# Coefficient products on half of the array in a two-layer graph network kernel

## The diff under test

A coefficient product takes the 64 rows of `sel` and of `comp` that belong to its group, and is placed on that half of the array's rows. Its output, its columns, its order and its waits stay.

```diff
                 k, g = divmod(n, STREAMS)
                 wait_step(pe, s, prod_ready, each=SLOTS, lag=1, more=C_FREE[n])
-                pe.matmul(bank[C_BANK[n]][:, :], sel[:, (g % 2) * KCH + k, :], comp[:, s.slot(2), g // 2, :],
-                          start=True, stop=True).then_inc(coef_done, 1)
+                o = 64 * (g % 2)
+                pe.matmul(bank[C_BANK[n]][:, :], sel[o:o + 64, (g % 2) * KCH + k, :],
+                          comp[o:o + 64, s.slot(2), g // 2, :], start=True, stop=True,
+                          tile_position=(o, 0)).then_inc(coef_done, 1)
```

## The program it belongs to

```python
x = h[src]; y = h[dst]                       # (212500, 32)
c = w_comp[etype]                            # (212500, 16), 86 edge types
xb = jnp.einsum('ei,bio->ebo', x, weight)    # 16 bases of 32 x 32
msg = jnp.einsum('eb,ebo->eo', c, xb)
a = jnp.tanh(jax.nn.relu(jnp.sum(x_hat * y_hat, axis=-1) / scale))
nei = jax.ops.segment_sum(a[:, None] * msg, dst, num_segments=N)
```

## Baseline

| | |
|---|---|
| measured time | 4432.94 us, median of 3 (4431.62 to 4434.5) |
| profiled execution | 4431.75 us, span 4430.0 us |
| TensorE matmul busy | 3804.0 us (86%), 21023 matmuls |
| VectorE busy | 2779.5 us (63%) |
| ScalarE busy | 914.5 us (21%) |
| GpSimd busy | 3288.4 us (74%) |
| the coefficient products | 1664, busy 588.1 us, 384 ns each |
| the multiplications by them | 1664 on VectorE, busy 1082.7 us, 682 ns each |
| from 2800 to 3200 us | TensorE 397.41, VectorE 346.29, GpSimd 303.71 us of 400; granted clock 1.00 |

### One profiled run, no edit

How to read it: one execution, slowest core, us unless ns; L and a number is a source line. 1 busy time by engine, 2 the same in 40 slices (tenths; PEclk the granted TensorE clock), 3 DMA queues, 4 the chain that set the end, 5 groups by cost and what they waited for, 6 DMA issues and landing times. The chain is left out here.

```text
span 4430.0 us, 70426 instructions
## 1 busy us (share of the span) xinstructions
PE 3804.0 (86%) x21023; PEld 1746.3 (39%) x21023; DVE 2779.5 (63%) x4460; ACT 914.5 (21%) x1615; POOL 3288.4 (74%) x3432
## 2 busy tenths in 40 slices
PE   5829999999999999981039999999999999999951
PEld 2415555555555554441013333333333333333321
DVE  5714444444444444435227888888888888888854
ACT  3501111111111111110012222222222222222211
POOL 7777777777777777767777777777777777777745
PEclk8969999999999999995569999999999999999975
DMA  8013333333333333323234555555555555555521
GB/s 330 14 46 99 95 89 91 95 92 94 94 90 91 94 92 85 88 62 61 40 80 133 142 143 139 139 138 142 142 142 139 138 139 143 142 142 139 139 54 32
DMA packets 412094, 485.93 MB, mean 110 GB/s; under 512 B 166723, under 2 KB 315616, under 8 KB 409824
## 3 DMA queue, kind: packets, MB, share of 16 engines
q1 hardware_dynamic: 270048, 240.88, 22.5%
q0 software_dynamic: 109696, 134.93, 13.3%
q10 hardware_dynamic: 32256, 109.07, 6.4%
HBM read 339.19 MB, written 145.33 MB: 109 GB/s over the span
## 5 line engine op out<-in xcount | busy, mean ns | idle before, releaser
L587 POOL DMA_INDIRECT xg<-h_dram,src_idx x1566 | 1504.2, 961 | 482.2 <-DMA xg<-h_dram,src_idx 446.2
L587 POOL DMA_INDIRECT xg<-in_x_dram,src_idx x1468 | 1398.7, 953 | 450.2 <-DMA xg<-in_x_dram,src_idx 414.2
L1050 DVE TENSOR_TENSOR late<-late,psum 128x512 f32<-128x512 f32 x1664 | 1082.7, 682 | 282.5 <-PE psum L1286 216.0
L1207 PE MATMUL psum<-late 128*128 128x448 bf16 x4116 | 827.3, 353 | 0.0
L1286 PE MATMUL psum<-comp,sel 128*128 128x512 bf16 x1664 | 588.1, 384 | 10.0 <-DVE late L1050 9.8
L1207 PEld LDWEIGHTS psum<-late 128*128 128x128 bf16 x4116 | 396.4, 98 | 443.4 <-issue 114.5
L971 DVE TENSOR_TENSOR_SCAN scan<-fresh,scan,psum 128x512 f32<-128x512 bf16 x103 | 131.9, 1280 | 675.5 <-PE psum L1250 675.5
L1295 PE MATMUL psum<-late,basis 128*32 128x512 f32 x3328 | 446.8, 609 | 0.0
L1360 PE MATMUL psum<-x,late 128*128 128x448 bf16 x1372 | 388.6, 353 | 0.0
L1286 PEld LDWEIGHTS psum<-comp,sel 128*128 128x128 bf16 x1664 | 153.6, 98 | 455.1 <-DVE late L1050 258.8
L732 ACT COPY late<-psum 128x512 f32<-128x512 f32 x416 | 234.0, 587 | 415.6 <-PE psum L1342 275.1
(11 more groups left out here) (151 smaller groups left out, 4454.6 us busy)
## 6 DMA issues: line engine op xcount, KB each, us to landing
sp_in<-spread SPq DMA_DIRECT2D x208, 256.0 KB, 3.2
late<-type_dram SPq DMA_DIRECT2D x104, 512.0 KB, 8.4
sum_rows<-early ACTq DMA_DIRECT2D x104, 512.0 KB
spread<-late ACTq DMA_DIRECT2D x16, 1664.0 KB
ea<-in_edge_t SPq DMA_DIRECT2D x104, 256.0 KB
keep<-keep_dram SPq DMA_DIRECT2D x832, 32.0 KB
max_rows<-out ACTq DMA_DIRECT2D x104, 256.0 KB, 2.1
xg<-h_dram,src_idx POOLq DMA_INDIRECT x1566
```

What stands on the lines that cost most here:

```text
L587: pool.indirect_dma_start(out=out, out_offset=None, in_=table, in_offset=bass.IndirectOffsetOnAxis(ap=index, axis=0), engine_sem=pool_issu ...
L1050: dve.tensor_tensor(prod[:, n % G_BUFS, :], x4[:, s.slot(2), g, :], bank[C_BANK[n]][:, :], ALU.mult).then_inc(prod_ready, 1)
L1207: last_ = pe.matmul(bank[8 - HOT + tile][:, 0:PICK * F], class_hot[:, s.slot(2), tile, c, :], x_parts[:, c, q, :], start=c == 0 and q == 0 ...
```

## Forecast, written ahead of the run

GpSimd was taken to pace layer 1's loop at 19.1 us a step. TensorE's added 1.05 us against 0.6 us of slack left about 0.4 us, over 104 steps 42 us: 4433 to 4475 us, range 4431 to 4560.

## On the chip

New time over old: 1.0147, so slower.

The changed kernel takes 4497.96 us (median of 6 runs, 4495.98 to 4499.67) against 4432.96 us before: a ratio of 1.0147, 95% interval 1.0134 to 1.0160. That is 65 us more.

A forecast was written before the change was run, and what follows sets the result against it.

The forecast's parts named there:

- A product on 64 rows is no shorter: Coefficient products, layer 1: a matmul streams its 512 columns however many rows it contracts, staying near 0.22 us start to start.
- A change of shape costs 0.10 to 0.12 us, and the half array is such a change: TensorE, layer 1: price carried over from products ahead of the column-tiled composition (0.32 us against 0.22) and the composition itself.
- Neighbours on opposite halves overlap, about 0.2 us for each of three pairs: Products 0 and 1, 6 and 7, 11 and 12 of each step overlap, worth about 0.6 us.
- GpSimd sets the step before the change, and TensorE after: Layer 1 message loop: GpSimd's row gathers pace it at 19.1 us a step; TensorE then sets the pace.
- 1.05 us of added work on TensorE, from 15 borders at 0.11 us less 0.6 us: TensorE, each layer 1 step: new shape changes cost 1.65 us, overlapping pairs give back 0.6 us, 1.05 us more.
- 0.6 us of slack: TensorE, each layer 1 step: room estimated from a few gaps like a product taking 0.40 us where 0.22 would do.
- What does not fit is about 0.4 us a step: Layer 1 loop: added TensorE work beyond its slack lengthens each of 104 steps by about 0.4 us, 42 us in all.
- Time off TensorE alone buys nothing: Layer 1 loop: GpSimd sets the pace and idles on gathers in flight, not on TensorE, so shortening TensorE alone gains nothing.

## Review

### Why the prediction was right, and where its sizes were off

The forecast was 4475 us within 4431 to 4560, slower with a chance of 0.60. The kernel took 4498 us against 4433. The main cause is the one named: the 64 x 128 placement makes TensorE change its tile shape at 15 borders a step between matmuls that had one shape before. That and the overlap of three pairs add 1.17 us of work to TensorE in a step that had about 0.55 us of room, so the step grew from 18.99 to 19.61 us, and 104 x 0.62 is 64 of the 65 us.

- *A product on 64 rows is no shorter.* Right. Alone among full-array matmuls it holds the next one off for 0.32 us, against 0.22 us with 128 rows.
- *A change of shape costs 0.10 to 0.12 us, and the half array is such a change.* Right as a mean: 0.10 us ahead of bfloat16 matmuls, 0.15 to 0.20 ahead of 32-bit ones. The trace before had no half-array matmul; the price was carried over from the column-tiled ones (0.32 us to the next start ahead of the composition). With every product on rows 0 to 63, so that the shape stays and the halves never change, a single product still cost 0.32 us and the kernel took 4560 us. With only the pairs on halves the single products went back to 0.21 us and the kernel to 4422 us. The Trainium skill, TensorEngine Tiling (Array Packing), under Key Properties, says that changing the tiling mode, and not just the tile, drains TensorE. The traces agree with it: two products on opposite halves, a change of tile alone, start together and take 0.32 us in all, and the change of mode costs.
- *Neighbours on opposite halves overlap, about 0.2 us for each of three pairs.* Right, 0.21 us each. Two products took 0.43 us to the next start before, and 0.32 us after with one change of shape in it. On one and the same half they took 0.53 us.
- *GpSimd sets the step before the change, and TensorE after.* Right. With 14 gathers a step in place of 15 the kernel before fell by 26 us (4406 us); the changed one stayed (4495 us) and GpSimd waited up to 2.2 us a step instead.
- *1.05 us of added work on TensorE, from 15 borders at 0.11 us less 0.6 us.* Too low. At a change of shape the weight load of the matmul behind it no longer runs beside the matmul ahead of it, so a border costs about the load that follows: 0.10 us at ten borders ahead of products and other bfloat16 matmuls, 0.15 us at four ahead of 32-bit turns, 0.20 us at the one ahead of the score sum. That is 1.80 us, less 0.63 us for the pairs, 1.17 us. The score sum, for one, takes 1.06 us to the next product where it took 0.86, with only 0.10 us of it for the border behind.
- *0.6 us of slack.* A little high. Two waits are gone after the change: 0.33 us for gathered rows ahead of the first turns, and 0.18 us (0.40 us for a product that needs 0.22) for a bank that ScalarE had to copy out. That is 0.51 us; 1.17 less the 0.62 us by which the step grew leaves 0.55, so 0.04 us is not placed. The two waits are of different kinds: with one gather a step less the first was gone from most steps and the second stayed at 0.40 us.
- *What does not fit is about 0.4 us a step.* This is where the sum fell short: 1.05 - 0.6 is 0.45, put as 0.4, and 0.62 us was measured. Each term was off by 0.05 to 0.12 us the same way, which makes 64 us out of 42.
- *Time off TensorE alone buys nothing.* Wrong in the small. The kernel with only the pairs on halves was 10 us faster than before the change (ratio 0.9978, 0.9968 to 0.9987). TensorE did not pay that directly: it stood idle for rows. The gathers were 9.5 us less busy, as a one-hot on VectorE fell 0.1 us earlier into one gather of each step, and that gather ended as much sooner.

Two things stay open. The shift of the one-hot was never made alone, so its share of the 10 us rests on the agreement of the two traces (0.10 us a step, 104 steps). And no run changed the length of a weight load alone, so that a border costs the load behind it is read from the traces, where the prices and the loads agree within 0.01 us.

### What to carry to other kernels

Halving the contraction of a matmul frees no time on TensorE; only a neighbour on the other half does, and the shape must pay for itself at both ends: each new border costs the weight load behind it (0.10 us for bfloat16, up to 0.20 us for 32-bit data here) against 0.21 us for each pair. All three pairs together gained 0.08 us a step. Count the borders in the order in which TensorE runs the matmuls, and use the half-array form for the neighbours that pair and not for those that stand alone among full-array work. Before adding work to an engine that is not the one setting the pace, add up its start-to-start gaps within one step: here TensorE's busy share of 99% hid about 0.55 us of room in 19, and the change asked for 1.17.

### What was not expected of the hardware

- A change of shape costs the weight load behind it, because in the traces that load no longer starts ahead of its matmul. Behind the same shape it started 0.21 us ahead (3011.38 for 3011.59) and cost nothing; behind another it starts with it (3014.15). So 32-bit matmuls pay more: 0.20 us ahead of the score sum, whose load takes 0.19 us.
- A GpSimd gather of 0.94 us that VectorE's bfloat16 one-hot (0.75 us) falls into is held until 0.12 us after the one-hot has ended. It was so at every start from 0.13 to 0.41 us into the gather, with 1.00 to 1.28 us for the gather. When the one-hot came 0.5 us into the gather, in the kernel with every product on rows 0 to 63, VectorE was held instead: the gather kept its time and the one-hot took 0.97 us.

```profile
3019.02 0.95 POOL L587 DMA_INDIRECT xg<-h_dram,src_idx  x1 [0.31 <-DMA xg<-h_dram,src_idx]
3019.51 0.97 DVE L1026 TENSOR_SCALAR late<-late,row_id 128x2048 bf16<-128x2048 bf16 x1
```

- The Trainium skill, SBUF — State Buffer, under Who interferes with whom, says that VectorE in a two-port mode and GpSimd take a shared port pair as an exclusive lock, held for the whole instruction. These rows agree that one blocks the other, in either direction. They do not show the gather holding the pair from its start, and here the measurement decides: the gather began first each time, and the one-hot still went ahead when it came within 0.41 us.
- A scan on VectorE whose two inputs lie in SBUF (1.28 us) holds gathers too. Each gather that started 0.1 to 1.0 us into it ended 2.03 us after the scan's start, in all seven traces; in the changed kernel that is 1.61 us (3010.04, scan at 3009.62). A scan of the same length that reads one input from PSUM held none. In the kernel before, 0.63 us into it:

```profile
3021.76 1.27 DVE L918 TENSOR_TENSOR_SCAN dt_<-keep,dt_,psum 128x512 f32<-128x512 bf16 x1
3022.39 0.94 POOL L587 DMA_INDIRECT xg<-h_dram,src_idx  x1 [0.30 <-DMA xg<-h_dram,src_idx]
```

- So the room that GpSimd has can be hidden inside its gathers. In the changed kernel TensorE paced the loop, GpSimd showed no wait for buffers, and its 0.66 us of room a step stood in the one gather beside the scan.
